# Cutting the rows of softmax probabilities and folded value weights along pairs of heads

**Trace summary.** How to read it: one execution, slowest core, us unless ns; L and a number is a source line. 1 busy time by engine, 2 the same in 40 slices (tenths; PEclk the granted TensorE clock), 3 DMA queues, 4 the chain that set the end, 5 groups by cost and what they waited for, 6 DMA issues and landing times.

```text
span 401.5 us, 9039 instructions
## 1 busy us (share of the span) xinstructions
PE 381.6 (95%) x2688; PEld 353.6 (88%) x2688; DVE 294.6 (73%) x643; ACT 312.2 (78%) x1367; POOL 290.0 (72%) x285
## 2 busy tenths in 40 slices
PE   6989899999999999999998999999989999999973
PEld 5777889999999889999998889999989899999962
DVE  5574768787887787877876777778777777787862
ACT  2565757999898559998969569989969569999871
POOL 8384187689865796688955895789847985799674
PEclk9999999999999999999999999999999999999998
DMA  6983890127440170236440260344530512222001
GB/s 215 397 277 113 333 292 4 64 65 181 144 161 13 54 252 22 73 119 153 131 153 0 83 227 22 117 113 101 148 135 0 168 50 63 64 76 89 14 14 41
DMA packets 29573, 47.57 MB, mean 118 GB/s; under 512 B 10465, under 2 KB 22626, under 8 KB 29538
## 3 DMA queue, kind: packets, MB, share of 16 engines
q1 hardware_dynamic: 28816, 46.45, 36.4%
q10 hardware_dynamic: 722, 0.74, 0.5%
HBM read 40.44 MB, written 6.74 MB: 118 GB/s over the span
## 4 chain that ended last, share of the span: by engine, by line
PE 62%; ACT 15%; POOL 6%; DMA 5%; issue 5%; DVE 4%; SPq 2%; POOLq 0%; DVEq 0%; ACTq 0%
PE bank L338 18%; PE bank L339 17%; PE bank L340 17%; ACT fs L702 7%; PE bank L502 6%; DMA fs<-in_wv 3%; DMA xrow<-in_x 2%; ACT attn L671 2%; POOL xrow L1099 2%; ACT g_hi L652 2%; POOL fs L1085 2%; ACT pt_hi L691 1%; PE bank L448 1%; PE bank L366 1%; ACT work L709 1%
## 5 line engine op out<-in xcount | busy, mean ns | idle before, releaser
L702 ACT ACTIVATE fs<-fs,negmax 128x77 f32<-128x77 f32 x512 | 177.9, 354 | 22.6 <-DVE negmax L927 11.9
L1085 POOL TENSOR_TENSOR fs<-fs,rsum 128x616 f32<-128x616 f32 x64 | 78.1, 1220 | 57.4 <-DVE rsum L938 57.4
L702 ACT ACTIVATION_READ_ACCUMULATOR fs<-fs,negmax 128x1 f32 x512 | 98.7, 193 | 0.0
L338 PE MATMUL bank<-vo_hi,pt_hi 128*128 128x256 f32 x320 | 92.5, 289 | 0.0
L1079 POOL TENSOR_TENSOR fs<-fs,rb 128x1232 f32<-128x1232 f32 x32 | 91.0, 2851 | 0.0
L339 PE MATMUL bank<-vo_lo,pt_hi 128*128 128x256 f32 x320 | 89.5, 280 | 0.0
L340 PE MATMUL bank<-vo_hi,pt_lo 128*128 128x256 f32 x320 | 89.5, 280 | 0.0
L922 DVE SCALAR_TENSOR_TENSOR fs<-fs,bank 128x462 f32<-128x462 f32 (+1 forms) x96 | 55.4, 578 | 32.0 <-PE bank L340 30.0
L338 PE MATMUL bank<-g_hi,x1T_hi 128*128 128x462 f32 (+1 forms) x192 | 71.8, 374 | 0.0
L339 PE MATMUL bank<-g_lo,x1T_hi 128*128 128x462 f32 (+1 forms) x192 | 67.1, 349 | 0.0
L340 PE MATMUL bank<-g_hi,x1T_lo 128*128 128x462 f32 (+1 forms) x192 | 66.8, 348 | 0.0
(11 more groups left out here) (146 smaller groups left out, 725.2 us busy)
## 6 DMA issues: line engine op xcount, KB each, us to landing
fs<-in_fside SPq DMA_DIRECT2D x32, 616.0 KB, 4.1
xT_sb<-in_xT SPq DMA_DIRECT2D x4, 1024.0 KB, 7.4
out<-work SPq DMA_DIRECT2D x32, 128.0 KB, 2.0
rb<-rb_rows SPq DMA_DIRECT2D x4, 616.0 KB, 5.7
xrow<-in_x SPq DMA_DIRECT2D x4, 512.0 KB, 5.7
xrow<-in_x SPq DMA_DIRECT2D x4, 384.0 KB, 3.2
blk_v_hi<-vh_parts SPq DMA_DIRECT2D x8, 154.0 KB, 4.8
blk_v_lo<-vh_parts SPq DMA_DIRECT2D x8, 154.0 KB, 4.9
```

What stands on the lines that cost most here:

```text
L338: mm(dst, a_hi, b_hi, start=start, stop=False)
L702: ins = nc.scalar.activation(e, e, ACT.Exp, bias=negmax[:, s % 2, h:h + 1], accum_out=sums[:, s % 2, h:h + 1])
L1085: g_.tensor_tensor(p, p, rsum[:, s % 2, h0:h1].unsqueeze(2).broadcast_to([P, h1 - h0, KEYS]), ALU.mult).then_inc(probs_ready, 1)
```

**Starting point.**

| what | us |
|---|---|
| time, median of 3 runs (lowest, highest) | 403.76 (402.8, 405.94) |
| time of the profiled execution | 403.27 |
| its span | 401.5 |
| TensorE matmul busy | 381.6 (95%) |
| ScalarE busy | 312.2 (78%) |
| VectorE busy | 294.6 (73%) |
| GpSimd busy | 290.0 (72%) |
| share of TensorE in the chain that ended last | 62% |
| load of half of the low value parts (`blk_v_lo`), issue to landing, median | 4.9 |
| TensorE busy in the first two tiles' steps of the second batch (143.9 to 157.4) | 13.50 of 13.50 |
| TensorE busy in the steps after them (157.4 to 197.0) | 39.60 of 39.60 |
| TensorE busy in the head of that batch (110.5 to 143.9) | 32.55 of 33.40 |

**Reference program.**

```python
# layer 0: one head, gated, x = gamma * out * sigmoid(...) + x
# layer 1:
qh = (q @ wq + bq).reshape(B, Lq, 16, 64).transpose(0, 2, 1, 3)
kh = (k @ wk + bk).reshape(B, 77, 16, 64).transpose(0, 2, 1, 3)
vh = (v @ wv + bv).reshape(B, 77, 16, 64).transpose(0, 2, 1, 3)
scores = einsum('bhqd,bhkd->bhqk', qh / sqrt(64), kh) + bias + graph_attn_bias
weights = softmax(scores, axis=-1)
ctx = einsum('bhqk,bhkd->bhqd', weights, vh)
out = ctx.transpose(0, 2, 1, 3).reshape(B, Lq, 16 * 64) @ wo + bo + q
out = layernorm(out) * ln_g + ln_b
```

**Change tried.** P and VO keep 10 chunks, but with other rows. Chunk c (0 to 7) has the 77 rows of the even head of pair c and the first 51 of the odd head. The last 26 keys of the eight odd heads lie in chunks 8 and 9, four heads each, 104 rows. A chunk of the first kind is one product of three passes; a chunk of leftovers is two, each over two heads stacked on the partitions, with weights rearranged for that (`wol_hi`, `wol_lo`, copied within the chip's memory once). The leftover columns of P are not contiguous, so VectorE, behind each reciprocal, multiplies them by the reciprocal sums into a buffer of their own (`rem`), from which they are transposed; GpSimd still scales all columns in place. The value parts are loaded with eight transfers per batch in place of four. The row of `bo` becomes row 104 of chunk 9, put there by two transfers, and two memsets of pads leave GpSimd.

```diff
 PAIRS = HEADS // 2
 HK = HEADS * KEYS
-HKP = -(-HK // P) * P
-CH = HKP // P
 PW = 2 * KEYS
+CUT = P - KEYS
+LEFT = KEYS - CUT
+LEFT_HEADS = 4
+LEFT_ROWS = LEFT_HEADS * LEFT
+LEFT_CHUNKS = PAIRS // LEFT_HEADS
+CH = PAIRS + LEFT_CHUNKS
+LEFT_PAIRS = PAIRS // 2
+LEFT_STRIDE = 2 * (2 * LEFT)
...
-VSTRIDE = PW + P
-VWIDTH = PAIRS * VSTRIDE
-ONE_ROW = 96
+LEFT_WIDTH = (LEFT_PAIRS - 1) * LEFT_STRIDE + 2 * LEFT
+VWIDTH = LEFT_WIDTH + PAIRS * P
+PAD_ROW = 96
...
-        bo_sb = sb("bo_sb", [P, D])
+        rem = sb("rem", [P, 2 * LEFT_CHUNKS * LEFT_ROWS])
+        wol_hi = sb("wol_hi", [P, LEFT_PAIRS, D], F32R)
+        wol_lo = sb("wol_lo", [P, LEFT_PAIRS, D], F32R)
...
+        def rem_slot(s, half):
+            at = ((s % 2) * LEFT_CHUNKS + half) * LEFT_ROWS
+            return rem[:, at:at + LEFT_ROWS]
...
-                        dst = blk[rows, :].bitcast(F32).rearrange("p (r n) -> p r n", r=PAIRS)[:, :, h * KEYS:(h + 1) * KEYS]
-                        src = v_dram[part, rows, :].rearrange("p (r n) -> p r n", r=PAIRS)[:, :, bass.ds(b * KEYS, KEYS)]
-                        sp.dma_start(dst, src).then_inc(v_loaded, 16)
+                        dst = blk[rows, LEFT_WIDTH:VWIDTH].bitcast(F32).rearrange("p (r n) -> p r n", r=PAIRS)
+                        src = v_dram[part, rows, :].rearrange("p (r n) -> p r n", r=PAIRS)
+                        if h == 0:
+                            sp.dma_start(dst[:, :, 0:KEYS], src[:, :, bass.ds(b * KEYS, KEYS)]).then_inc(v_loaded, 16)
+                        else:
+                            sp.dma_start(dst[:, :, KEYS:P], src[:, :, bass.ds(b * KEYS, CUT)]).then_inc(v_loaded, 16)
+                    src = v_dram[part, DK:P, :].rearrange("p (q r n) -> p q r n", q=LEFT_PAIRS, r=2)
+                    for h in range(2):
+                        dst = blk[h * DK:(h + 1) * DK, 0:LEFT_PAIRS * LEFT_STRIDE].bitcast(F32).rearrange("p (q n) -> p q n", q=LEFT_PAIRS)
+                        sp.dma_start(dst[:, :, h * LEFT:(h + 1) * LEFT], src[:, :, h, bass.ds(b * KEYS + CUT, LEFT)]).then_inc(v_loaded, 16)
...
+            sp.wait_ge(bo_ready, 2)
+            sp.wait_ge(bo_hi_ready, 1)
+            for vo, part in ((vo_hi, wol_hi), (vo_lo, wol_lo)):
+                sp.dma_start(vo[LEFT_ROWS:LEFT_ROWS + 1, CH - 1, :].bitcast(F32), part[0:1, 0, :].bitcast(F32)).then_inc(bo_stored, 16)
             sp.wait_ge(rb_stored, 16)
             load_rb(0)
             sp.wait_ge(v_stored, 64)
             load_v(0)
+            sp.wait_ge(bo_stored, 32)
+            for wol, whole in ((wol_hi, wo_hi), (wol_lo, wo_lo)):
+                src = whole[DK:P, :, :].bitcast(F32).rearrange("p (q r) n -> p q r n", r=2)
+                for h in range(2):
+                    sp.dma_start(wol[h * DK:(h + 1) * DK, :, :].bitcast(F32), src[:, :, h, :]).then_inc(wol_loaded, 16)
...
-                    pe.wait_ge(v_loaded, 64 * (b + 1))
+                    pe.wait_ge(v_loaded, 128 * (b + 1))
                     if not prev:
                         pe.wait_ge(wo_lo_ready, 1)
-                        pe.wait_ge(bo_ready, 2)
                 if n < 2:
                     pe.wait_ge(gated, b * TILES + TILES - NG + n + 1)
                 elif n == 2:
                     pe.wait_ge(x1T_lo_ready, (b + 1) * TILES)
                 else:
                     pe.wait_ge(vo_lo_ready, b * VO_FILLS + n - 2)
+                if n == VO_FILLS - 1 and not prev:
+                    pe.wait_ge(wol_loaded, 64)
                 for half in range(2):
                     c = 2 * n + half
                     dst = VO_BANK[n % len(VO_BANK)][:, half * D:(half + 1) * D]
-                    pairs = [pr for pr in range(PAIRS) if pr * PW < (c + 1) * P and (pr + 1) * PW > c * P]
-                    for pr in pairs:
-                        at = pr * VSTRIDE + c * P - pr * PW
-                        ins = three_pass(dst, blk_v_hi[:, at:at + P], blk_v_lo[:, at:at + P], wo_hi[:, pr, :], wo_lo[:, pr, :],
-                                         pr == pairs[0], pr == pairs[-1])
+                    if c < PAIRS:
+                        at = slice(LEFT_WIDTH + c * P, LEFT_WIDTH + (c + 1) * P)
+                        ins = three_pass(dst, blk_v_hi[:, at], blk_v_lo[:, at], wo_hi[:, c, :], wo_lo[:, c, :], True, True)
+                    else:
+                        for i in range(2):
+                            q = 2 * (c - PAIRS) + i
+                            at = slice(q * LEFT_STRIDE - i * 2 * LEFT, q * LEFT_STRIDE - i * 2 * LEFT + LEFT_ROWS)
+                            ins = three_pass(dst[0:LEFT_ROWS, :], blk_v_hi[:, at], blk_v_lo[:, at], wol_hi[:, q, :], wol_lo[:, q, :], i == 0, i == 1)
...
-                    ins = nc.tensor.transpose(T_BANK[PT_BANK[k]][:, (c - c0) * P:(c - c0 + 1) * P],
-                                              f_slot(s, c * P, (c + 1) * P), ident[:, :])
+                    dst = T_BANK[PT_BANK[k]][:, (c - c0) * P:(c - c0 + 1) * P]
+                    if c < PAIRS:
+                        ins = nc.tensor.transpose(dst, f_slot(s, c * PW, c * PW + P), ident[:, :])
+                    else:
+                        ins = nc.tensor.transpose(dst[0:LEFT_ROWS, :], rem_slot(s, c - PAIRS), ident[:, :])
...
+                r = P if n < VO_FILLS - 1 else LEFT_ROWS
+                copy(vo_hi[0:r, 2 * n:2 * n + 2, :].rearrange("p c n -> p (c n)"), VO_BANK[n % len(VO_BANK)][0:r, :]).then_inc(vo_hi_ready, 1)
...
-                    ins = v.memset(part[ONE_ROW:P, CH - 1, :].bitcast(F32), 0.0)
+                    ins = v.memset(part[PAD_ROW:P, PAIRS:CH, :].bitcast(F32), 0.0)
+                v.memset(pt_hi[PAD_ROW:P, PAIRS:CH, :].bitcast(F32), 1.0)
+                ins = v.memset(pt_lo[PAD_ROW:P, PAIRS:CH, :].bitcast(F32), 0.0)
...
-                v.reciprocal(rsum[:, s % 2, h0:h1], sums[:, s % 2, h0:h1]).then_inc(rsum_ready, 1)
+                v.reciprocal(rsum[:, s % 2, h0:h1], sums[:, s % 2, h0:h1]).then_inc(rsum_chain, 1)
+                dve.wait_ge(rsum_chain, 2 * (b * TILES + s) + half + 1)
+                r = slice(half * LEFT_HEADS, (half + 1) * LEFT_HEADS)
+                v.tensor_tensor(rem_slot(s, half).rearrange("p (r n) -> p r n", n=LEFT),
+                                f_slot(s).rearrange("p (r n) -> p r n", n=PW)[:, r, P:PW],
+                                rsum[:, s % 2, :].rearrange("p (r h) -> p r h", h=2)[:, r, 1:2].broadcast_to([P, LEFT_HEADS, LEFT]),
+                                ALU.mult).then_inc(rsum_ready, 1)
```

More of the change, by code:

```diff
@@ L88, in build @@
         kh_all = sb("kh_all", [P, PAIRS, AK])
-        bq_blk = sb("bq_blk", [P, PAIRS * HEADS])
         m_all = sb("m_all", [P, DC, (NB - 1) * KEYS + P])
@@ L108, in build @@
         rb1 = sb("rb1", [P, HK])
-        fs = sb("fs", [P, SLOTS * HKP])
+        fs = sb("fs", [P, SLOTS * HK])
         pt_hi = sb("pt_hi", [P, CH, P], F32R)
@@ L141, in build @@
         w123 = xrow[:, 0:3 * DC * D].rearrange("p (w n) -> p w n", w=3)
+        bo_sb = rem[0:1, 0:D]
+        bq_blk = rem[:, D:D + PAIRS * HEADS]
         wsum = attn[:, 0:DC * D]
@@ L180, in build @@
         vh_hi_ready, wo_hi_ready, wo_lo_ready, bo_ready = (sem(n) for n in ("vh_hi_ready", "wo_hi_ready", "wo_lo_ready", "bo_ready"))
+        bo_stored, wol_loaded = (sem(n) for n in ("bo_stored", "wol_loaded"))
         bo_hi_ready = sem("bo_hi_ready")
@@ L184, in build @@
         vvs_hi_ready, vvs_lo_ready, pads_set, bq_ready, warm_ready = (sem(n) for n in ("vvs_hi_ready", "vvs_lo_ready", "pads_set", "bq_ready", "warm_ready"))
-        vvs_chain, pool_chain, rb_stored, rb_loaded = (sem(n) for n in ("vvs_chain", "pool_chain", "rb_stored", "rb_loaded"))
+        vvs_chain, rb_stored, rb_loaded = (sem(n) for n in ("vvs_chain", "rb_stored", "rb_loaded"))
         energy_filled, g_filled, attnT_filled = (sem(n) for n in ("energy_filled", "g_filled", "attnT_filled"))
@@ L197, in build @@
         s_biased, negmax_ready, rsum_ready, pT_lo_ready = (sem(n) for n in ("s_biased", "negmax_ready", "rsum_ready", "pT_lo_ready"))
+        rsum_chain = sem("rsum_chain")
         negmax_early = sem("negmax_early")
@@ L204, in f_slot @@
         def f_slot(s, a=0, b=HK):
-            return fs[:, (s % SLOTS) * HKP + a:(s % SLOTS) * HKP + b]
+            return fs[:, (s % SLOTS) * HK + a:(s % SLOTS) * HK + b]
+        def rem_slot(s, half):
+            at = ((s % 2) * LEFT_CHUNKS + half) * LEFT_ROWS
+            return rem[:, at:at + LEFT_ROWS]
         SETUP = ([("kT0", i, "act") for i in range(DC)] + [("vT0", i, "dve") for i in range(DC)]
@@ L214, in build @@
         VVS_DONE = FILL_OF["vvs", NB - 1] + 1
-        N_PADS_EARLY, N_PADS = 6, 10
+        N_PADS_EARLY, N_PADS = 5, 9
         def evacuated(i):
@@ L606, in _ @@
             act.dma_start(bias_rows, rows[R_B1:R_B3 + 1, :].partition_broadcast(P)).then_inc(ld_vec, 16)
-            act.dma_start(bo_sb[ONE_ROW:ONE_ROW + 1, :], bo).then_inc(ld_vec, 16)
+            act.dma_start(bo_sb, bo).then_inc(ld_vec, 16)
```

(23 more changed lines are left out.)

**After the run.** The kernel now needs 2.4% more time.

The changed kernel takes 414.39 us (median of 4 runs, 412.62 to 417.1) against 403.82 us for the kernel before beside it. The ratio is 1.0239, with a 95% interval of 1.0203 to 1.0276 (the two medians alone give 1.026, inside it): slower by 10.6 us, where 402.5 us was forecast. The profiled execution has a span of 410.6 us; that of the kernel before had 401.5.

What follows compares the result with a forecast made beforehand. TensorE was taken to bound the kernel from the end of a batch's head to its last tile. Sum: 403.8 - 7.2 + 0.5 + 2.2 + 1.2 + 2.0 = 402.5 us, range 398 to 407.

Steps and rivals of the forecast that it cites:

- The price of the multiply: Leftover multiply between reciprocal and signal to GpSimd: 104 columns wide, estimated at 0.28 us, 0.32 with the hand-over.
- 2.2 for the steps: New stall near 0.1 us in five or six steps a batch, as second-half scaling has about 0.22 us slack.
- 1.2 for batch ends and tail: Last tile of each batch and the kernel's tail lack slack to hide the multiply: 1.2 us together.
- -7.2 for the 60 fewer matmuls: VO on TensorE: 36 matmuls a batch for 51, each removed one saving 0.12 us; 1.8 us a batch.
- + 0.5 for a busy ScalarE: Part of the matmul saving lost, estimated 0.5 us, because ScalarE has little slack in the first two tiles' steps.
- + 2.0 for late loads: First batch: four more value transfers of about 0.65 us delay the first VO matmul about 2 us, TensorE idle.
- strongest way to be slower: Multiply of 0.5 us delays 24 steps by 0.35 us; with late loads about 409 us. Slower by over 1%: 0.12.

**Why the prediction was wrong.**

**The main cause.** The change was forecast to take the kernel from 403.8 to 402.5 us and took it to 414.4. It adds a VectorE multiply with two SBUF inputs behind each reciprocal, and 20 of the 64 were held up by a GpSimd instruction, 13 of them to about 2.0 us in place of 0.27. Without the multiply the changed kernel takes 400.1 us. Kept for the second half of the heads alone, where no hold-up occurs, it gives 404.0 us. The remaining 10 to 11 us are those of the first half, whose multiply meets GpSimd's bias add. In a step of 8.8 us it starts at 181.72 and ends at 183.72, against a bias add from 180.72 to 183.58. That the hold-up is most of this cost, and not the work, is shown by cutting GpSimd's bias add in four: the longest multiply fell from 2.25 to 0.80 us and the time to 406.8, with no VectorE instruction changed. The kernel before, given the same multiply with a result that nothing reads, rises from 404.4 to 416.6 us, so the new layout isn't needed for the loss.

**The price of the multiply: right alone, wrong in place.** The prediction read 0.28 us off two neighbours (8 columns in 0.19, 256 columns in 0.43); the median is 0.267. The step that failed is the use of that price beside a busy GpSimd: the sum put the multiply at 3.4 us in all (2.2 for the steps, 1.2 for batch ends and tail) and had nothing for the first half of the heads in the steps. Measured, the multiply costs 14.3 us (414.4 against 400.1), 10 to 11 of them from that half. One neighbour reads one input from PSUM, the other has one input, so neither could show the conflict. The trace of the kernel before did show it, in the setup, on a subtraction of the same kind (`vvs_lo<-work,vvs_hi`, both inputs in SBUF; min/median/max in ns):

```profile
L862 DVE TENSOR_TENSOR vvs_lo<-work,vvs_hi x4: 677/1633/2002, 20.7 to 27.5; 77x512 fp32r<-77x512 f32 x4
```

And in its timeline, VectorE first, then GpSimd:

```profile
22.79 2.00 DVE L862 TENSOR_TENSOR vvs_lo<-work,vvs_hi 77x512 fp32r<-77x512 f32 x1
```

```profile
21.36 5.70 POOL L1173 TENSOR_TENSOR vo_lo<-fs,vo_hi 128x1024 fp32r<-128x1024 f32 x2
```

This one ends at 24.79, behind the first of GpSimd's two, which ends at 24.25. The same instruction takes 0.68 us at best and 2.0 us beside GpSimd. A spread of three to one on one shape was the thing to look for.

The Trainium skill, page "SBUF — State Buffer", section "Who interferes with whom", says that a VectorE instruction with two SBUF inputs contends with a GpSimd instruction that reads SBUF, since the second input comes through a read interface the two share; its section "Summary: rules for kernel authors" says that the second one to issue fully blocks until the first finishes. This case agrees: the multiply of 181.72 lasted through the 1.86 us left of the bias add, and with the bias add in four pieces it lasted no longer than 0.80 us.

**Where the delay lands.** The prediction looked at the multiply of the second half, because its scaling has only 0.2 us of slack ahead of the transposes, and forecast 0.1 us a step. This was about right for that half: with it alone, a step is 8.10 us in place of 7.95, and the time rises by 3.9 us over no multiply, where 3.4 were forecast. The first half's multiply isn't in the sum; a place for it would have been the idle time of VectorE ahead of the last score addition (1.25 us in a normal step). A multiply of 0.27 us fits in there. One of 2.0 us does not: the addition starts 1.05 us behind the last scores matmul (182.58 to 183.63) in place of 0.34, and these 0.71 us pass on through maxima, second reciprocal, multiply, scaling and transposes. With the 0.14 of the second half they make the 0.85 us by which this step is longer (8.80 against 7.95). ScalarE waits too: its wait for the maxima rose from 11.9 to 21.9 us over the kernel.

**The gain of the new layout: about as forecast.** The sum without the multiply's two terms is -7.2 for the 60 fewer matmuls, + 0.5 for a busy ScalarE and + 2.0 for late loads, so -4.7 us. The changed kernel without the multiply measured 4.3 us under the kernel before. In the second batch, the stretch from the last tile's transposes in its head to the first transposes behind the making of VO (the folded value and output weights) shrank from 25.61 us (131.66 to 157.27) to 24.16 (130.68 to 154.84), by 1.45 us. The third and fourth batches give 1.52 and 1.47, where (7.2 - 0.5) / 4 = 1.7 was forecast. The first transposes behind the last batch's tile steps came 6.4 us early (374.99 against 381.40). From there to the end the profiled execution took 21.7 us in place of 20.1; I estimate that 1.4 of these 1.6 us were lost while the granted clock was 0.50 (15 matmuls, each 0.09 us further apart).

**The first batch's loads: 2 us forecast, 0.3 to 0.6 measured.** Each of the eight issues took about 0.65 us, as expected, and the last pair went out 3.07 us later (53.88 against 50.81), 0.43 of it because the first one did (49.87 against 49.44). But the transfers of the low parts, now smaller, land 2.1 to 3.7 us behind their issue (median 2.9), not the 4.9 us carried over from those before. The first VO matmul comes 0.7 us late, and 1.0 us without the multiply, where the trace books 0.30 us of waiting for these loads. Of this, 0.41 us stood already before the loads mattered: the transposes in front of that matmul start at 56.46 against 56.05. So 0.3 to 0.6 us are left for the loads.

**The losing side was named too weakly.** The prediction's strongest way to be slower was a multiply of 0.5 us, delaying all 24 steps by 0.35 us, for 409 us. The real one is a multiply of 2.0 us in 13 of 32 tiles, which lengthens the steps behind it by up to 0.85 us, at 414.4 us. None of the ways named there had GpSimd hold VectorE up.

**What to carry to other kernels.**

Before adding a VectorE instruction with two SBUF inputs, look at what GpSimd runs at that time: where GpSimd ran an instruction that reads SBUF, the price here was the rest of that instruction and the work of the new one behind it (1.86 + 0.14 us in the step shown), and the VectorE instructions behind it started later. Look in the profile for one shape with a wide spread of durations; the hold-up is booked as busy time of VectorE (here 294.6 to 334.2 us), not as idle time with a releaser. If the instruction must stay, keep GpSimd's instructions short or away from it: the bias add in four pieces in place of one won back 7.6 of the 14.3 us that the multiply cost here.

**What the runs showed of the hardware.**

- All 20 held-up multiplies end 0.12 to 0.14 us behind the GpSimd instruction that they overlap (183.72 against 183.58), and the 44 that overlap none take 0.27 us. With GpSimd's bias add in four pieces a multiply ends while pieces are left (0.80 us at most).
- The size of the held-up instruction does not set how long it is held; only the part behind GpSimd's end grows with it. That part is 0.12 to 0.14 us for 104 columns and 0.54 us for 512 (24.79 against 24.25, in the setup of the kernel before). In the changed kernel's setup the subtraction of one row of 256 elements took 4.54 us, and ended 0.28 us behind a GpSimd subtraction of 2,048 columns (36.68 against 36.40):

```profile
L863 DVE TENSOR_TENSOR wol_lo<-rem,wol_hi x1: 4536/4536/4536, 32.1 to 32.1; 1x256 fp32r<-1x256 f32 x1
```

```profile
31.86 4.54 POOL L1213 TENSOR_TENSOR wo_lo<-fs,wo_hi 128x2048 fp32r<-128x2048 f32 x1 [1.66 <-ACT wo_hi L663]
```

- Three kinds of VectorE instruction with only one input in SBUF were not held. In the changed kernel the score additions and the low parts of the probabilities (one input in PSUM, one in SBUF) and the maxima (one input, in SBUF) overlap GpSimd's work in most tiles and keep their durations, each of the first two in two sizes:

```profile
L955 DVE SCALAR_TENSOR_TENSOR fs<-fs,bank x96: 460/626/637, 61.2 to 388.2; 128x462 f32<-128x462 f32 x64, 128x308 f32<-128x308 f32 x32
```

```profile
L989 DVE TENSOR_TENSOR pt_lo<-bank,pt_hi x96: 408/682/692, 72.8 to 401.3; 128x512 fp32r<-128x512 f32 x64, 104x256 fp32r<-104x256 f32 x32
```

```profile
L960 DVE TENSOR_REDUCE negmax<-fs x32: 955/1436/1437, 63.8 to 388.7; 128x16 f32<-128x1232 f32 x28, 128x10 f32<-128x770 f32 x4
```

- The granted clock fell to 0.50 for 3.2 us in the tail of one profiled execution, that of the changed kernel without the multiply, behind 2.0 us in which TensorE was busy for 0.93. What made it fall is open: in the tail of the kernel before TensorE was busy for 1.12 of the 3.0 us from 382 to 385, and the clock stayed at 1.00 there and in the matmuls behind.
